# The tail of a two-layer perceiver kernel: two table loads, an unbinding, two chains of gate arithmetic and a normalised batch change their places

**Trace summary.** One profiled execution on the slowest core, in us unless ns is written; L12 is line 12 of the kernel. 1 busy time (PEld: TensorE's weight loads), 2 busy tenths in 40 slices (PEclk: granted clock), 3 DMA queues, 4 the chain that ended last, 5 costly groups with the idle time before them and its releaser, 6 DMA issues.

```text
span 892.0 us, 19681 instructions
## 1 busy us (share of the span) xinstructions
PE 861.8 (97%) x6832; PEld 528.4 (59%) x6834; DVE 603.6 (68%) x1567; ACT 476.7 (53%) x903; POOL 420.6 (47%) x394
## 2 busy tenths in 40 slices
PE   8999999999999999889999999999999999888998
PEld 7888887557567556644444444444444444467766
DVE  2576555664523222878888898888888888578875
ACT  3344443551112122578888888888888888632110
POOL 1332222000241010158888888888888888622000
PEclk9999999999999999999999999999999999999999
DMA  7954497904514514797665555665555662710220
GB/s 240 299 176 157 169 370 276 334 5 151 168 42 83 119 37 139 184 279 169 83 89 87 76 76 69 87 87 82 79 76 70 87 88 80 143 47 1 48 49 24
DMA packets 78391, 109.86 MB, mean 123 GB/s; under 512 B 27036, under 2 KB 64544, under 8 KB 74307
## 3 DMA queue, kind: packets, MB, share of 16 engines
q1 hardware_dynamic: 73019, 93.70, 48.4%
q0 software_dynamic: 4960, 14.96, 4.5%
q10 hardware_dynamic: 360, 0.50, 0.2%
HBM read 86.29 MB, written 21.06 MB: 120 GB/s over the span
## 4 chain that ended last, share of the span: by engine, by line
PE 83%; DVE 6%; issue 3%; SPq 3%; ACT 2%; DMA 2%; DVEq 0%; ACTq 0%; POOL 0%
PE bank L1540 13%; PE bank L1567 11%; PE bank L1514 7%; PE bank L1393 6%; PE bank L1196 5%; PE bank L1183 5%; PE bank L1794 4%; PE bank L1552 4%; PE bank L1421 3%; PE bank L1149 3%; DVE region L2280 3%; PE bank L1361 2%; PE bank L1279 2%; PE bank L1270 2%; PE bank L1854 2%
## 5 line engine op out<-in xcount | busy, mean ns | idle before, releaser
L771 POOL TENSOR_TENSOR region<-region 128x512 int32<-128x512 int32 x256 | 321.0, 1275 | 56.8 <-ACT region L1044 56.2
L1044 ACT ACTIVATE region<-bank 128x512 f32<-128x512 f32 x512 | 276.8, 595 | 74.4 <-PE bank L1552 56.5
L2280 DVE CUSTOM_DVE_ANT_0 xnT<-bank,region 128x1024 bf16<-128x1024 f32 x128 | 156.2, 1220 | 36.0 <-issue 34.6
L1540 PE MATMUL bank<-region 128*128 (+1 forms) x1024 | 158.5, 276 | 2.3 <-ACT region L1044 1.7
L2280 DVE CUSTOM_DVE_ANT_0 region<-bank,region 128x1024 bf16<-128x1024 f32 x128 | 156.3, 1221 | 0.4
L1567 PE MATMUL bank<-region 128*32 128x256 f32 x2048 | 139.5, 386 | 0.0
L1540 PEld LDWEIGHTS bank<-region 128*128 128x128 bf16 x1024 | 79.6, 100 | 99.7 <-ACT region L1044 53.9
L1567 PEld LDWEIGHTS bank<-region 128*32 128x32 f32 x2048 | 59.0, 109 | 46.7 <-issue 15.3
L1514 PE MATMUL bank<-region,xnT 64*128 64x512 bf16 x248 | 80.0, 383 | 4.6 <-DVE region L2280 1.4
L718 POOL DMA_DIRECT2D keys_split<-region x48 | 36.3, 758 | 97.6 <-DVE region L2045 97.6
L1516 PE MATMUL bank<-region,xnT 64*128 64x512 bf16 x248 | 80.0, 383 | 0.0
(11 more groups left out here) (412 smaller groups left out, 1322.8 us busy)
## 6 DMA issues: line engine op xcount, KB each, us to landing
region<-keys_split SPq DMA_DIRECT2D x224, 128.0 KB, 4.9
region<-in_ctx SPq DMA_DIRECT2D x32, 512.0 KB, 7.2
keys_split<-region POOLq DMA_DIRECT2D x48, 256.0 KB, 4.1
region<-in_L_ffn_we_gate SPq DMA_DIRECT2D x8, 688.0 KB
region<-in_L_ffn_we_up SPq DMA_DIRECT2D x8, 688.0 KB
region<-in_mask_1x1xSxS_ik SPq DMA_DIRECT2D x1, 4096.0 KB, 16.6
region<-in_L_ffn_we_down SPq DMA_DIRECT2D x8, 512.0 KB
mask_kept<-region SPq DMA_DIRECT2D x1, 2048.0 KB, 9.7
```

The source lines that it names most:

```text
L771: nc.gpsimd.tensor_tensor(out=bits, in0=bits, in1=keep4[k], op=ALU.mult).then_inc(probs_kept, 1)
L1044: nc.scalar.activation(prob4[n % PROBS].rearrange("p a b -> p (a b)"), bank[:, SCORE4[n], :], ACT.Exp, scale=SCALE4).then_inc(exp4_ready, 1)
L1540: last = mm(bank[:, SCORE4[n], k * S:(k + 1) * S], slab[s][:, t * P:(t + 1) * P], qT4[:, bass.ds(u, 1), :].rearrange("p o q -> p (o q)"), ...
L2280: v.tensor_tensor_reduce(out=junk[q], in0=bank[:, 3 + 2 * q:5 + 2 * q, :].rearrange("p a b -> p (a b)"), in1=maskN[:, q, 2 * c * CH:2 * (c ...
```

**Timings so far.**

| | us |
|---|---|
| median of three runs | 899.25 |
| the three runs | 899.25, 894.66, 903.61 |
| the profiled execution, device time | 893.69 |
| its span | 892.0 |
| TensorE busy | 861.8 (97%) |
| VectorE busy | 603.6 (68%) |
| ScalarE busy | 476.7 (53%) |
| POOL busy | 420.6 (47%) |

**Computes.**

```python
# block 5: holographic attention, per batch
query, keys, values = (unit_projection(x @ W.T + b) for W, b in (q, k, v))  # f / (|f| + 1e-8) on the FFT
s   = cumsum(ifft(fft(keys) * fft(values)))            # bind, running sum over rows
out = ifft(fft(s) * conj(fft(query)))                  # unbind
# block 6: mixture of 16 attention experts of 64 columns
logits = normalize(x) @ normalize(sim) - sigmoid(gates)
# experts with logits > 0; where there are none, the best two
rw = softmax(where(mask > 0, relu(logits), -inf))
q, k, v = (einsum('te,ted->td', rw, x @ proj_e) for proj in (q_proj, k_proj, v_proj))
attn = causal_softmax(q @ k.T / 8) @ v
x = x + einsum('ted,edc->tc', attn[:, None] * rw[..., None], o_proj)
```

**Modification.**

**ScalarE.** The gates' exponential, which depends on inputs alone, moves ahead of `squares(1)`, and behind it stands a square root of one number into an unused cell. Another one-number exponential stands behind `roots(5)`. The loads of the tables move with them.

**TensorE.** `o5_T(0)` comes ahead of the spin between it and the spectra, the spin is halved and stands behind it; the next spin is halved as well; the one of 14 ahead of `batch_norm_T(8)` is gone, and this call moves behind projections 5 to 7. It then waits also for ScalarE's copy of the shares out of bank 4, where they now lie (WT6). `logits6(1)` comes two projections later. Before, between the inverse of batch 1 (L1773) and the projections behind the second norm's turn (L1667; L1843 turns the shares, L1149 is a spin):

The semaphores `qk6_psum` and `qk6_ready` and two uses of the norms' semaphores become `turned6_psum` and `turned6_ready`; SP waits for the latter. The core of the diff:

```diff
-HEAD6, SCORE6, AV6, PT6, WT6, OUT6 = (4, 5), (7, 6), (7, 6), ((4, 3), (5, 7)), (7, 3), ((3, 3), (7, 5))
+HEAD6, SCORE6, AV6, PT6, WT6, OUT6 = (4, 5), (7, 6), (7, 6), ((4, 3), (5, 7)), (4, 3), ((3, 3), (7, 5))
...
+            act.wait_ge(in_gate, 16 * DC + 32)
+            nc.scalar.activation(col6[:, 0, :], gates6, ACT.Exp, scale=-1.0).then_inc(gate_exp, 1)
+            nc.scalar.activation(small[0:1, 6:7], ones[0:1, 0:1], ACT.Sqrt)
             squares(1)
             sums_out(RING - 1, U4 - 1)
             squares(2)
-            act.wait_ge(in_gate, 16 * DC + 32)
-            nc.scalar.activation(col6[:, 0, :], gates6, ACT.Exp, scale=-1.0).then_inc(gate_exp, 1)
...
             roots(5)
+            nc.scalar.activation(small[0:1, 7:8], ones[0:1, 0:1], ACT.Exp)
             o5T_out(1)
             gate_weights(0)
+            weights_out(0)
             batch_norm_out(6, 1)
             row_squares(1)
-            weights_out(0)
...
             spectra(4)
-            spin(T5[1], 8)
             o5_T(0)
+            spin(2, 4)
             inverse(0)
             spectra(5)
-            spin(T5[1], 16)
+            spin(T5[1], 8)
...
             project(4)
-            spin(T5[1], 14)
-            batch_norm_T(xn[:, QT:TT, :], 8)
             weights_T(0)
             for k in range(5, 8):
                 project(k)
+            pe.wait_ge(turned6_ready, 1)
+            batch_norm_T(xn[:, QT:TT, :], 8)
+            for k in range(8, 10):
+                project(k)
             logits6(1)
-            for k in range(8, HALF6 + 3):
+            for k in range(10, HALF6 + 3):
                 project(k)
...
             query_sizes(0)
+            invert_tile(2, 0)
             layer_scale(6, halves[1], xn5[1])
-            invert(2, 0)
+            link(invert_tile(2, 1))
             scale_queries(0)
+            unbind(0)
             spectrum_out(3)
-            unbind(0)
...
+            def gates_beside_sizes(b):
+
+                r = rows(b)
+                size, none, top = red[:, 2, r], red[:, 3, r], red[:, 4, r]
+                link.older(v.tensor_scalar(eq[:, r, :], first[:, r, :], -1.0e30, None, ALU.mult))
+                link.older(v.tensor_scalar(active[:, r, :], logit[:, r, :], 0.0, None, ALU.is_gt))
+                link.older(v.tensor_tensor(eq[:, r, :], eq[:, r, :], logit[:, r, :], ALU.add))
+                link.older(v.tensor_scalar(relu[:, r, :], logit[:, r, :], 0.0, None, ALU.max))
+                link.older(v.tensor_reduce(red[:, 0, r], eq[:, r, :], AX.X, ALU.max))
+                link.older(v.tensor_reduce(top, relu[:, r, :], AX.X, ALU.max))
+                link.older(v.tensor_tensor(rank[:, r, :], eq[:, r, :], per_row(red[:, 0, r]), ALU.is_equal))
+                v.tensor_tensor(prob[:, r, :], relu[:, r, :], per_row(top), ALU.subtract).then_inc(exp6w_arg, 1)
...
+                link(v.tensor_tensor(second[:, r, :], rank[:, r, :], per_row(red[:, 1, r]), ALU.is_equal))
+                link(v.tensor_tensor(fallback[:, r, :], first[:, r, :], second[:, r, :], ALU.add))
+                link(v.tensor_tensor(fallback[:, r, :], fallback[:, r, :], per_row(none), ALU.mult))
+                link(v.tensor_tensor(fallback[:, r, :], fallback[:, r, :], active[:, r, :], ALU.add))
...
             unbind_beside_gates()
-            gate_rest(0)
-            gate_best(0, eq, second)
-            gate_active(0)
-            gate_arguments(0)
+            gates_beside_sizes(0)
+            gate_shares(0)
+            for k in range(3):
+                gather(k)
             add_inverse(1)
-            gate_shares(0)
+            gather(3)
             layer_scale(8, halves[1])
-            for k in range(8):
+            for k in range(4, 8):
                 gather(k)
```

More of the change, by code:

```diff
@@ L390, in build @@
         logit6 = A1.take([TT, E6])
+        gate6 = A1.take([2, TT, E6])
         qkv = A1.take([TT, QKV])
@@ L1097, in heads_out @@
             def heads_out(b):
-                act.wait_ge(qk6_psum, b + 1)
+                act.wait_ge(turned6_psum, 2 * b + 2)
                 nc.scalar.activation(qT6[0:HD6, b * S:(b + 1) * S], bank[0:HD6, HEAD6[b], 0:S], ACT.Copy)
                 nc.scalar.activation(kT6[0:HD6, b * S:(b + 1) * S], bank[0:HD6, HEAD6[b], S:2 * S], ACT.Copy)\
-                   .then_inc(qk6_ready, 1)
+                   .then_inc(turned6_ready, 1)
             def numerators6(t):
@@ L1118, in weights_out @@
             def weights_out(b):
-                act.wait_ge(xnT_psum, NORMS + b + 1)
-                nc.scalar.activation(wT6[0:E6, b * S:(b + 1) * S], bank[0:E6, WT6[b], 0:S], ACT.Copy)                   .then_inc(xnT_ready, 1)
+                act.wait_ge(turned6_psum, 2 * b + 1)
+                nc.scalar.activation(wT6[0:E6, b * S:(b + 1) * S], bank[0:E6, WT6[b], 0:S], ACT.Copy)\
+                   .then_inc(turned6_ready, 1)
             batch_norm_out(5, 0)
@@ L1805, in heads_T @@
                                                ident[:, :])
-                last.then_inc(qk6_psum, 1)
+                last.then_inc(turned6_psum, 1)
             def scores6(b):
-                pe.wait_ge(qk6_ready, b + 1)
-                pe.wait_ge(xnT_ready, NORMS + 1)
+                pe.wait_ge(turned6_ready, 2 * b + 2)
                 for q in range(QT):
@@ L1822, in probs_T @@
                 if t == 1:
-                    pe.wait_ge(xnT_ready, NORMS + 2)
+                    pe.wait_ge(turned6_ready, 3)
                 for k in range(q + 1):
@@ L1843, in weights_T @@
                     last = nc.tensor.transpose(bank[0:E6, WT6[b], q * P:(q + 1) * P], weight[:, b * QT + q, :], ident[:, :])
-                last.then_inc(xnT_psum, 1)
+                last.then_inc(turned6_psum, 1)
             def out_part(b, q, j0, j1):
@@ L2407, in invert, with invert_tile @@
                 link(v.reciprocal(m, m))
+            def invert_tile(n, t):
+                m = magr[:, n, t, :]
+                return v.reciprocal(m, m)
             def scale_keys(b):
@@ L2483, in _ @@
             scale_keys(1)
-            logit = logit6
+            logit, active, relu = logit6, gate6[:, 0, :, :], gate6[:, 1, :, :]
             eq, rank, first, second, fallback = (pick[:, k, :, :] for k in range(5))
@@ L2514, in gate_best @@
                 link(v.tensor_tensor(hot[:, r, :], rank[:, r, :], per_row(red[:, 1, r]), ALU.is_equal))
[L2516 to L2529, removed]
-                link(v.tensor_tensor(fallback[:, r, :], fallback[:, r, :], eq[:, r, :], ALU.add))
-            def gate_arguments(b):
-                r = rows(b)
-                link(v.tensor_scalar(rank[:, r, :], logit[:, r, :], 0.0, None, ALU.max))
-                link(v.tensor_reduce(red[:, 2, r], rank[:, r, :], AX.X, ALU.max))
-                v.tensor_tensor(prob[:, r, :], rank[:, r, :], per_row(red[:, 2, r]), ALU.subtract).then_inc(exp6w_arg, 1)
             def gate_shares(b):
@@ L2651, in _ @@
             gather(8)
+            gather(9)
             gate_logits(1)
-            gather(9)
+            gather(10)
             gate_best(1, logit, first)
-            gather(10)
-            gate_rest(1)
             gather(11)
-            gate_best(1, eq, second)
+            gates_beside_sizes(1)
             gather(12)
-            gate_active(1)
             gather(13)
-            gate_arguments(1)
+            gate_shares(1)
             gather(14)
-            gate_shares(1)
             gather(15)
```

10 lines of the change are left out of this document (7 added, 3 removed).

**Estimate beforehand.** From 786 to 834 VectorE's chain, with ScalarE's in it, was taken to bound the kernel. Gains of 3.6 up to o5_T(1) plus 3.1, less 0.1, gave 6.6 us; from the four-run mean 897.8 that is 891.2, range 885.9 to 898.2.

**Outcome.** Faster: a run takes 0.69% less time than it did.

The changed kernel takes 890.7 us (median of 20 runs, 888.3 to 899.6) against 898.7 (20 runs, 893.5 to 909.6). The ratio is 0.9931, with an interval from 0.9905 to 0.9958: 3.8 to 8.5 us less. The profiled execution took 890.6 us with a span of 888.9.

The account below looks back on a forecast made before the run.

Parts of the forecast that it names:

- First table: Table load ahead of squares(1): VectorE's idleness before L2401 goes, about 1.3 us; squares(1) keep 1.0 us of cover.
- Unbinding: Ahead of spectra: half the reciprocal fills VectorE's wait for POOL's root; about 1.8 us more, o5_T(0) 3.1 earlier.
- First norm: batch_norm_T(7): halved spin leaves TensorE waiting 0.6 us; norm turned 4.1 us earlier, about 1.1 more.
- Second unbinding: Up to o5_T(1): VectorE's own work sets it, 0.5 us given back; 3.6 earlier, TensorE's wait 1.5.
- Gates: VectorE's 16 gate instructions, two chains alternating: 2.3 us instead of 3.5, second load preloaded; gains nothing by itself.
- the rival: Late second norm: alternating saves nothing, VectorE's norm comes 1.2 us later, TensorE waits, gain 5.4; chance 0.17.
- Second norm: batch_norm_T(8) behind projections 5 to 7: 28 spin passes go, about 3.1 us; TensorE and VectorE meet within 0.1.
- the clock falls once: New TensorE waits bring one 3.4 us stretch at low clock, costing 1.7 us, gain 4.9; chance 0.12.

Follow-up runs that it names:

- e11: The changed kernel profiled a third time, no edit: tail (t0, start of ScalarE's last exponentials, to last write of x) 97.67 us, no low clock in it.
- e2: Changed kernel with the gates' exponential back behind squares(2) and both one-number activations removed: tail 99.53 us, time 0.993 of before.
- e6: Changed kernel with two small VectorE instructions on the similarity norm moved ahead of spectrum_out(4): tail 97.49 us, time 0.998 of before.
- e5: Changed kernel with all 16 gate instructions each waiting for the one before, same order: tail 98.69 us, time 0.9974 of before.
- e4: Changed kernel with the second norm and its spin of 14 back ahead of weights and projections 5 to 7: tail 100.80 us, time 1.001 of before.
- e7: Changed kernel with the spin ahead of the first norm raised from 16 passes to 24: tail 97.68 us, time 0.9947 of before.
- e1: The changed kernel run and profiled again, no edit: tail 100.35 us with 6.8 us of low clock, ratio 0.9872.
- e8: Changed kernel without the spins ahead of the first norm and behind o5_T(0): tail 100.1 us with 6.8 us of low clock, time 0.9947 of before.
- e12: Second profile of the changed kernel without the spins ahead of the first norm and behind o5_T(0): tail 100.2 us with 6.8 us of low clock.
- e3: Changed kernel with the first unbinding back behind spectrum_out(3), reciprocal whole, spin ahead of o5_T(0): tail 100.26 us, time 0.9953 of before.

**Why the prediction was right, step by step.**

Predicted were 891.2 us, 885.9 to 898.2, within 1%; measured 890.7 and 0.9931. The step sums hold up at their own marks, but that the total came within 0.5 us of the measured median is partly luck: the base taken, 897.8, lies 0.9 us under the median of 20 runs of before, and the medians differ by 8.0 us where 6.6 was forecast. In us after t0, as predicted (its times less 785.45) and as e11 shows at full clock:

| mark | predicted | e11 |
|---|---|---|
| first norm | 27.05 | 27.14 |
| o5_T(1) | 36.15 | 36.07 |
| second norm | 45.3 | 44.97 |
| heads_T(0) | 60.75 | 60.49 |
| gain at the end | 6.6 | 6.75 |

- **First table:** 1.3 predicted, 1.31 by e2. The cover held: squares(1) ended at 789.87, their reader L2384 came at 790.90, and VectorE waited for nothing.
- **Unbinding:** o5_T(0) waited for nothing, as said, and came 3.16 us earlier than in before (3.1 predicted). Undone alone it costs 1.87 there, 1.56 at the norm.
- **First norm:** predicted 0.6 of wait, measured 0.99, with the norm at its mark within 0.1. TensorE was free 0.2 sooner, and the norm 0.1 later. By e6, the slow instructions beside POOL held it by 0.2 us.
- **Second unbinding:** the wait before o5_T(1) is 1.19, not 1.5. The sum had it as 1.01 + 0.5, with a gain of 4.1 at the first norm. It took that norm's turn in before from the end of the spins, 816.6; the row of the turn itself has 816.45, so its own mark gives 3.95. Measured were 3.86 there and 3.63 at o5_T(1) (3.6 predicted). The row of before:

```profile
816.45 0.60 PE L1667 MATMUL bank<-ident,xn 128*128 128x128 f32 x4
```

- **Gates:** 2.3 predicted, 2.24 measured; the earlier trace rows's 0.12 was the right bound. "Nothing by itself" holds for the old order at most, which no run tried with them. In the new order e5 costs 1.02 (the rival had 1.2) and the missing second dummy about 0.5 (without both, o5_T(1) comes 1.33 later and the tail is 1.86 longer), since both stand ahead of the second norm, which TensorE reaches just behind VectorE.
- **Second norm:** 3.1 predicted, 3.13 by e4. The two did not meet within 0.1: in e11 VectorE ended the norm at 44.61, 0.36 us before TensorE turned it at 44.97 without a wait. The sum's own terms for VectorE give 830.45, not 830.6, and measured it was 830.06 on that scale.

The parts undone singly give 1.86 + 1.56 + 3.13 + 1.02 = 7.57, more than the 6.75 together. That a delay of one is partly taken up by the wait of another would explain it; no run undoes two at once. One part was never undone: the spin ahead of the first norm cut from 32 passes to 16. In e7, 24 passes end 0.1 us ahead of the norm, so 8 more would hold it up by about 0.8 us (an estimate at 0.11 us a pass).

**What was mis-sized** is the rival "the clock falls once". It had 0.12 and happened in two of the five profiles whose order up to there is that of after and whose first norm lies alike (after, e1, e4, e5, e11), the first of them the profiled run; it was priced at 1.7 us for 3.4 us of low clock and was 6.8 us long, for 2.47 (one of 3.4 us, ahead of t0, costs 1.57). Its mechanism, that removed spins leave waits close together, fits these profiles but is not shown, as said above. By the rule the prediction gave itself (clock under 1.00 between 797 and 850), this step failed in that execution. The forecast of the time survived as the fall is rare enough and cheap enough: 6.75 and 4.28 weighted three to two are 5.8 us, in the interval from 3.8 to 8.5. The Trainium skill (TensorE: Matmul & The Clock Gate, "What's actually happening") says that idleness brings the low clock back; e8 and e12 agree, but e11 shows that the waits of 0.99 and 0.78 us can pass without it, and the profile of after that one of 2.31 us can.

**The starting point.** The forecast took 6.6 from the mean of the four executions of before, 897.8, not from the profiled one, 893.7. This was needed: from the profiled run it would have been 887.1, under all 20 runs of after. t0 itself lies between 785.45 and 802.39 in these profiles, though nothing ahead of it was changed.

**What to carry to other kernels.**

Where TensorE is busy with spins, the profile's 97% says nothing; find the engine that the spins wait for, shift its chain step by step, and check each step at its own mark rather than in the total. An order with several dependent parts has to be undone part by part: what a forecast puts at nothing by itself (a preloaded table, alternating chains) can be worth half a us or one once a consumer is moved close behind it. And where spins are taken out, price the waits that they leave at the low clock, for a length that the work behind them shows, with what later waits give back.

**What the runs showed of the hardware that I had not expected.**

The scatter of this kernel goes mostly with TensorE's clock. Each run lists its granted clock; low time is 2 x (1 - clock) x span. In a fit over the 170 executions whose clock is listed, with a level of its own for each kernel, the time rises by 0.54 us for each us at the low clock, and what is left scatters by 1.7 us, where the times of one kernel scatter by 4.6. At equal low time before lies 7.5 us over after (give or take 0.8), in line with the tail's 6.75. Mean low time is 15 to 16 us in both (67 and 25 executions). These means can be off by 4 us against each other, so they can't tell whether the falls in the tail add anything.

The low clock also comes where TensorE is not idle. A stage of e3, far ahead of the change (columns as above):

```profile
157.00:173.00 16.00, 16.00 (x67) 9.23 (x66) 7.13 (x13) 7.29 (x22) 0.00 (x0) 0.50 1.06 356
```

TensorE is busy 16 of 16 us at 0.50, with the DMA engines full. What brought this on stays open; no run here tried it.

VectorE's work beside POOL can stretch: the same 128x258 instruction (L2384) took 0.43 us alone and 1.02 beside POOL's products, the 128x16 one ahead of the reciprocal of the root 0.17 (e6) and 0.70 (after). But it does not always: two more of these instructions ran beside POOL's products in 0.42 us (after, 806.81) and 0.43 (e6, 813.87). In e6 POOL's product was the longer one instead, 0.95 us where after has 0.73:

```profile
807.77 0.73 POOL L792 TENSOR_TENSOR region<-region 128x258 f32<-128x258 f32 x1
```

```profile
813.94 0.95 POOL L792 TENSOR_TENSOR region<-region 128x258 f32<-128x258 f32 x1
```

By e6, the two slow instructions cost the path 0.2 us.
